# Local attention on one core: key blocks of v placed by transfers, unpadded transposes of p, a weighted sum in 64x64 quadrants

### Which function is being tuned?

```python
    def local_attention(q, k, v):            # 16 heads of 64, n = 128, WINDOW = 32
        ...
        bk2, bv2 = (look(bk), look(bv))      # a window of 32 queries sees its own 32 keys and the 32 before
        ...
        sim = jnp.einsum('bhwie,bhwje->bhwij', bq, bk2) * QK_SCALE
        sim = jnp.where(mask, -jnp.finfo(sim.dtype).max, sim)
        attn = jax.nn.softmax(sim, -1)
        out = jnp.einsum('bhwij,bhwje->bhwie', attn, bv2)
        return out.reshape(b, h, n, d)

    def attn_layer(x, Wqkv, qs, ksc, Wo):
        ...
        qkv = x @ Wqkv
        q, k, v = jnp.split(qkv, 3, -1)
        ...
        q = l2norm(q) * qs
        k = l2norm(k) * ksc
        ...
        q = q * cos * scale + rotate_half(q) * sin * scale
        k = k * cos * inv + rotate_half(k) * sin * inv
        out = local_attention(q, k, v)
        out = out.transpose(0, 2, 1, 3).reshape(b, n, INNER)
        return out @ Wo
    ...
    for i in range(DEPTH):                   # 6 layers
        x = attn_layer(shift_tokens(x), Wqkv[i], q_scale[i], k_scale[i], Wo[i]) + x
        x = ffn_layer(shift_tokens(x), ln_g[i], ln_b[i], W1[i], b1[i], W2[i], b2[i]) + x
    return x
```

### What was edited?

In the local transformer, the exponentials stay in a compact layout (`sd`: head pair, head of the pair, 64 keys), are scaled there by VectorE as before, and are transposed as they lie, in one set of four 128x128 blocks. The padded `pr`, its zeros and its transfers are gone. Four transfers a unit instead copy blocks of v to the partitions at which the quadrants need them (`vm`, `vs`). The weighted sum is 24 products of 64 rows by 64 columns, with 64, 32 and 32 moving columns for the first two, the third and the last window, into two PSUM banks, which two ScalarE copies empty. The first window takes its keys without a block of zeros. `tc`, `mx`, `den` and `rden` have two buffers each, Wo is laid out for the new order of heads, PSUM banks are reused by waiting for their last reader, the weighted sum comes one slot earlier, and the lists of all five queues are written anew (those of VectorE and TensorE are shown).

```diff
         qr = sb("qr", [P, 2, 2 * UH * DH])
         qT = sb("qT", [P, 4, P])
-        kT = sb("kT", [P, 4, WINDOW + P])
-        v1 = sb("v1", [P, 5, UH, DH])
-        mx = sb("mx", [P, 2, 4])
-        sd = sb("sd", [P, 2, 2, 4, KEYS])
-        pr = sb("pr", [P, 2, 2, 4, P])
-        prT = sb("prT", [P, 2, 4, P])
-        den = sb("den", [P, UH])
-        rden = sb("rden", [P, UH])
+        kT = sb("kT", [P, 4, P])
+        v1 = sb("v1", [P, 4, 2, 4, DH])
+        vs = sb("vs", [P, 4, 4, DH])
+        vm = sb("vm", [P, 4, 4, DH])
+        mx = sb("mx", [P, 2, 2, 4])
+        sd = sb("sd", [P, 2, 4, 2, KEYS])
+        prT = sb("prT", [P, 4, P])
+        den = sb("den", [P, 2, UH])
+        rden = sb("rden", [P, 2, UH])
...
+            def place(i):
+
+                if 0 <= i < N:
+                    v = i % 4
+                    sp.wait_ge(v_ready, i + 1)
+                    sp.dma_start(vm[0:HALF, v, :, :], v1[WINDOW:WINDOW + HALF, v, 0, :, :]).then_inc(placed[v], 16)
+                    sp.dma_start(vm[HALF:, v, :, :], v1[WINDOW:WINDOW + HALF, v, 1, :, :]).then_inc(placed[v], 16)
+                    sp.dma_start(vs[0:HALF, v, :, :], v1[HALF:, v, 0, :, :]).then_inc(placed[v], 16)
+                    sp.dma_start(vs[HALF:, v, :, :], v1[0:HALF, v, 1, :, :]).then_inc(placed[v], 16)
+
...
             def subtract(i):
                 if 2 <= i < N + 2:
                     if i >= 4:
-                        dve.wait_ge(placed[i % 2], 16 * WINDOWS * ((i - 4) // 2 + 1))
+                        dve.wait_ge(pT_done, i - 3)
                     dve.wait_ge(mx_done, i - 1)
-                    dve.tensor_tensor(sd[:, i % 2, :, :, :], scores[:, :, :, :],
-                                      mx[:, :, :].unsqueeze(3).to_broadcast([P, 2, 4, KEYS]),
+                    dve.tensor_tensor(sd[:, i % 2, :, :, :].rearrange("p c r k -> p r c k"), scores[:, :, :, :],
+                                      mx[:, i % 2, :, :].unsqueeze(3).to_broadcast([P, 2, 4, KEYS]),
                                       ALU.subtract).then_inc(sd_done, 1)
...
+            def inverse(i):
+                if 2 <= i < N + 2:
                     dve.wait_ge(den_done, i - 1)
-                    dve.reciprocal(rden[:, :], den[:, :]).then_inc(rden_done, 1)
+                    if i >= 4:
+                        dve.wait_ge(norm_done, i - 3)
+                    dve.reciprocal(rden[:, i % 2, :], den[:, i % 2, :]).then_inc(rden_done, 1)
 
             def scale(i):
                 if 2 <= i < N + 2:
                     dve.wait_ge(rden_done, i - 1)
-                    e = sd[:, i % 2, :, :, :].rearrange("p r c k -> p (r c) k")
-                    dve.tensor_tensor(e, e, rden[:, :].unsqueeze(2).to_broadcast([P, UH, KEYS]), ALU.mult)\
+                    e = sd[:, i % 2, :, :, :].rearrange("p c r k -> p (c r) k")
+                    dve.tensor_tensor(e, e, rden[:, i % 2, :].unsqueeze(2).to_broadcast([P, UH, KEYS]), ALU.mult)\
...
+            def copy_p(i):
+                if 3 <= i < N + 3:
+                    act.wait_ge(pT_done, i - 2)
+                    act.activation(prT[:, :, :], psT0[:, :, :], ACT.Copy).then_inc(pT_ready, 1)
...
-                    act.activation(v1[:, i % 5, :, :], psV[:, :].rearrange("p (n d) -> p n d", d=DH),
+                    act.activation(v1[:, i % 4, :, :, :].rearrange("p r c d -> p c r d"),
+                                   psV[:, :].rearrange("p (c r d) -> p c r d", r=2, d=DH),
                                    ACT.Copy).then_inc(v_ready, 1)
 
...
+            def copy_out0(i):
+                if 3 <= i < N + 3:
+                    w = (i - 3) % 2
+                    act.wait_ge(pv_done, i - 2)
+                    act.activation(oT[:, 4 * w:4 * w + 2, :], psV[:, 0:2 * P].rearrange("p (c q) -> p c q", c=2),
+                                   ACT.Copy).then_inc(oT0_ready, 1)
+
+            def copy_out1(i):
+                if 3 <= i < N + 3:
+                    w = (i - 3) % 2
+                    act.wait_ge(pv_done, i - 2)
+                    act.activation(oT[:, 4 * w + 2:4 * w + 4, :], psT1[:, 0:2, :], ACT.Copy).then_inc(oT1_ready, 1)
...
+            def free(bank):
+
+                if read[bank]:
+                    pe.wait_ge(*read[bank])
+
...
             def transpose_p(i):
-                if 4 <= i < N + 4:
-                    v = i % 2
-                    pe.wait_ge(placed[v], 16 * WINDOWS * ((i - 4) // 2 + 1))
+                if 3 <= i < N + 3:
+                    pe.wait_ge(norm_done, i - 2)
+                    free("t0")
                     for ch in range(4):
-                        mm = pe.transpose(psT0[:, ch, :], pr[:, v, 1, ch, :], c.ident[:, :])
-                    mm.then_inc(pT0_done, 1)
-                    for ch in range(4):
-                        mm = pe.transpose(psT1[:, ch, :], pr[:, v, 0, ch, :], c.ident[:, :])
-                    mm.then_inc(pT1_done, 1)
+                        mm = pe.transpose(psT0[:, ch, :], sd[:, (i - 3) % 2, ch, :, :].rearrange("p r k -> p (r k)"),
+                                          c.ident[:, :])
+                    mm.then_inc(pT_done, 1)
+                    read["t0"] = (pT_ready, i - 2)
...
-                if 4 <= i < N + 4:
-                    pe.wait_ge(pT0_ready, i - 3)
-                    pe.wait_ge(pT1_ready, i - 3)
-                    if i < N:
-                        pe.wait_ge(v_ready, i + 1)
-                    if i >= 5:
-                        pe.wait_ge(oT_ready, i - 4)
-                    for ch in range(4):
-                        for r in range(2):
-                            mm = pe.matmul(psV[DH * r:DH * r + DH, P * ch:P * ch + P], v1[:, (i - 4) % 5, 2 * ch + r, :],
-                                           prT[:, r, ch, :], start=True, stop=True)
+                if 3 <= i < N + 3:
+                    v = (i - 3) % 4
+                    pe.wait_ge(pT_ready, i - 2)
+                    pe.wait_ge(v_ready, i - 2)
+                    pe.wait_ge(placed[v], 64 * ((i - 3) // 4 + 1))
+                    free("v")
+                    free("t1")
+                    out = (psV[:, 0:2 * P].rearrange("p (c q) -> p c q", c=2), psT1[:, 0:2, :])
+                    first = (v1[0:HALF, v, 0, :, :], vs[HALF:, v, :, :])
+                    middle = (vm[0:HALF, v, :, :], vm[HALF:, v, :, :])
+                    last = (vs[0:HALF, v, :, :], v1[HALF:, v, 1, :, :])
+                    for h in range(2):
+                        for keys, q in ((first, slice(0, HALF)), (middle, slice(HALF, HALF + WINDOW)),
+                                        (last, slice(HALF + WINDOW, P))):
+                            for half in range(2):
+                                for r in range(2):
+                                    mm = pe.matmul(out[r][DH * half:DH * half + DH, h, q], keys[r][:, 2 * h + half, :],
+                                                   prT[DH * r:DH * r + DH, 2 * h + half, q], start=True, stop=True)
                     mm.then_inc(pv_done, 1)
+                    read["v"] = (oT0_ready, i - 2)
+                    read["t1"] = (oT1_ready, i - 2)
 
...
                         for w in range(WINDOWS):
+                            k = WINDOW * max(0, w - 1)
                             for r in range(2):
                                 rows = slice(DH * r, DH * r + DH)
                                 mm = pe.matmul(psS[WINDOW * w:WINDOW * w + WINDOW, r, KEYS * ch:KEYS * ch + KEYS],
                                                qT[rows, ch, WINDOW * w:WINDOW * w + WINDOW],
-                                               kT[rows, ch, WINDOW * w:WINDOW * w + KEYS],
+                                               kT[rows, ch, k:k + KEYS],
...
-    masked = (query < key) | (query > key + WINDOW) | (key < 0)
+    key = np.maximum(query // WINDOW - 1, 0) * WINDOW + np.arange(2 * WINDOW)[None, :]
+    masked = (query < key) | (query > key + WINDOW)
     mask = np.where(masked, f(-3.0e38), f(0.0))
...
 
             for i in range(0, SLOTS, 4):
-                add_ffn(i)
                 rotated(i)
                 maximum(i)
+                cosine(i)
+                squares(i)
+                hidden(i, 0)
                 subtract(i)
-                cosine(i)
+                moments(i)
+                rotate(i)
+                variance(i)
+                layer_norm(4 + i + 0)
+
+                hidden(i + 1, 2)
                 denominator(i)
+                rotated(i + 1)
+                inverse(i)
+                maximum(i + 1)
                 scale(i)
-                squares(i)
-                add_attention(i)
-                rotate(i)
-                layer_norm(4 + i)
-
-                maximum(i + 1)
+                hidden(i + 1, 1)
                 subtract(i + 1)
-                rotated(i + 1)
-                denominator(i + 1)
-                scale(i + 1)
-                moments(i + 1)
-                hidden(pair_at(i + 1, UP_AT), 0)
```

(244 more changed lines are left out.)

98 lines of the change are left out of this document (38 added, 60 removed).

### What does the profiler show before the change?

How to read it: one execution, slowest core, us unless ns; L and a number is a source line. 1 busy time by engine, 2 the same in 40 slices (tenths; PEclk the granted TensorE clock), 3 DMA queues, 4 the chain that set the end, 5 groups by cost and what they waited for, 6 DMA issues and landing times.

```text
span 2333.1 us, 61168 instructions
## 1 busy us (share of the span) xinstructions
PE 1999.3 (86%) x25172; PEld 1452.8 (62%) x25172; DVE 1871.6 (80%) x2875; ACT 1467.7 (63%) x2426; POOL 1196.9 (51%) x525
## 2 busy tenths in 40 slices
PE   6992553468999999999999999999999999999996
PEld 5771342336676666666666666666666767666665
DVE  6873014478998999899999989898999999899993
ACT  3550211156777777777777777777777777777772
POOL 0003223166666665656565666656566656656661
PEclk9995786689999999999999999999999999999997
DMA  1001221112211122121222112221212111111211
GB/s 42 7 4 36 88 75 44 49 28 49 51 28 30 31 51 56 28 34 24 56 45 37 28 30 43 56 39 28 34 36 62 35 30 31 30 31 30 35 29 26
DMA packets 274724, 88.92 MB, mean 38 GB/s; under 512 B 240417, under 2 KB 266402, under 8 KB 274466
## 3 DMA queue, kind: packets, MB, share of 16 engines
q1 hardware_dynamic: 272418, 81.01, 18.0%
q0 software_dynamic: 2048, 4.20, 0.6%
HBM read 29.59 MB, written 5.24 MB: 15 GB/s over the span
## 4 chain that ended last, share of the span: by engine, by line
PE 33%; DVE 16%; POOL 15%; issue 7%; ACT 5%; SPq 3%; DMA 1%; DVEq 0%; POOLq 0%; ACTq 0%
POOL d_rn L1070 9%; PE d_psQK L1445 7%; PE d_psV L1504 4%; PE d_psM L1540 4%; POOL d_ts L1062 4%; DVE d_qr L1155 3%; PE d_psS L1521 3%; ACT d_raw L1297 3%; PE d_psM L1582 3%; PE d_psT L1468 2%; PE d_psT L1491 2%; DVE d_fve L1197 2%; DVE d_tc L1163 2%; SPq L1004 2%; PE d_psT L1481 2%
## 5 line engine op out<-in xcount | busy, mean ns | idle before, releaser
L1062 POOL TENSOR_TENSOR d_ts<-d_raw,d_tab 128x1024 f32<-128x1024 f32 x192 | 457.2, 2381 | 520.9 <-ACT d_raw L1297 520.9
L1070 POOL TENSOR_TENSOR d_rn<-d_ss,d_mhalf 128x16 f32<-128x16 f32 x192 | 620.6, 3232 | 177.7 <-DVE d_ss L1171 176.2
L1445 PE MATMUL d_psQK<-d_w_qkv,d_xsT 128*128 128x512 f32 x768 | 364.2, 597 | 0.8 <-ACT d_xsT L1284 0.8
L1155 DVE SCALAR_TENSOR_TENSOR d_qr<-d_rn,d_rs 128x1024 f32<-128x1024 f32 x192 | 239.1, 1245 | 75.3 <-POOL d_rn L1070 72.8
L1308 ACT ACTIVATE d_prT<-d_psT 128x512 f32<-128x512 f32 x192 | 114.6, 597 | 265.5 <-PE d_psT L1468 265.5
L1297 ACT ACTIVATE d_raw<-d_psQK 128x1024 f32<-128x1024 f32 x192 | 195.8, 1020 | 113.0 <-PE d_psQK L1445 113.0
L1504 PE MATMUL d_psV<-d_prT,d_v 128*64 128x128 f32 x3072 | 210.4, 278 | 39.2 <-ACT d_v L1313 38.6
L1163 DVE TENSOR_TENSOR d_tc<-d_psQK,d_tab 128x1024 f32<-128x1024 f32 x192 | 234.0, 1219 | 11.5 <-ACT d_raw L1297 7.4
L1171 DVE TENSOR_REDUCE d_ss<-d_sq 128x16 f32<-128x1024 f32 x192 | 233.2, 1215 | 11.3 <-ACT d_sq L1321 7.7
L1178 DVE TENSOR_TENSOR d_rs<-d_tc,d_ts 128x1024 f32<-128x1024 f32 x192 | 235.1, 1225 | 0.0
L1445 PEld LDWEIGHTS d_psQK<-d_w_qkv,d_xsT 128*128 128x128 f32 x768 | 139.7, 192 | 121.2 <-issue 118.3
(11 more groups left out here) (184 smaller groups left out, 3795.6 us busy)
## 6 DMA issues: line engine op xcount, KB each, us to landing
d_pr<-d_sd SPq DMA_DIRECT2D x576, 64.0 KB, 2.2
d_w_qkv<-in_L_ffn_Wqkv SPq DMA_DIRECT2D x36, 256.0 KB, 3.0
d_pr<-d_sd SPq DMA_DIRECT2D x192, 32.0 KB, 2.0
b_w<-in_L_ffn_W SPq DMA_DIRECT2D x16, 256.0 KB, 3.2
d_w<-in_l_w SPq DMA_DIRECT2D x18, 192.0 KB, 2.6
d_w_o<-in_L_ffn_Wo SPq DMA_DIRECT2D x12, 256.0 KB, 3.1
d_xs<-d_Y SPq DMA_DIRECT2D x48, 64.0 KB, 2.0
d_xs<-d_Y SPq DMA_DIRECT2D x48, 56.0 KB, 2.0
```

The costliest lines, as they stand in the source:

```text
L1062: pool.tensor_tensor(ts[:, i % 2, :, :].rearrange("p (a h) d -> p a h d", a=2), raw[:, i % 2, :, :].rearrange("p (a h) d -> p a h d", a=2) ...
L1070: pool.tensor_tensor(rn[:, i % 2, :], ss[:, i % 2, :], mhalf[:, :], ALU.pow).then_inc(rn_done, 1)
L1155: dve.scalar_tensor_tensor(out=qr[:, v, :].rearrange("p (h d) -> p h d", d=DH), in0=rn[:, v, :].unsqueeze(2).to_broadcast([P, 2 * UH, DH]) ...
L1445: mm = pe.matmul(psQK[:, qk, :], xsT[:, n % 2, :], w_qkv[:, l % 2, at:at + UH * DH], start=True, stop=True)
```

### How fast was the old version?

| | us |
|---|---|
| median of 3 executions | 2336.04 (2329.91 to 2337.03) |
| profiled execution | 2334.93, span 2333.1 |
| busy: TensorE, VectorE, ScalarE, GpSimd | 1999.3 (86%), 1871.6 (80%), 1467.7 (63%), 1196.9 (51%) |

### Did it help?

The edit saved 7.8% of the run time.

| | us |
|---|---|
| before, median | 2334.61 (2329.91 to 2337.03) |
| after, median | 2152.95 (2150.69 to 2154.44) |
| ratio | 0.9223, 95% interval 0.9206 to 0.9241 |

The account below looks back on a forecast made before the run. VectorE's 8.63 us a unit was taken as the floor, with TensorE no longer limiting. Half its idle time plus 0.08 us of the addition, 0.48 us x 192 = 92 us, gave 2336 - 92 = 2244 us; range 2185 to 2315 us.

Parts of the forecast that it names:

- two nearly full engines wait for each other: Local transformer: VectorE busy 8.63 and TensorE 8.88 of 9.43 us a unit; VectorE's 0.80 us idle comes from queue waits.
- TensorE's saved work: Local transformer unit: four transposes fewer (0.60 us) and a shorter weighted sum lower TensorE by about 1.04 us.
- VectorE's arithmetic stays, so its 8.63 us a unit is the floor: Local transformer unit: VectorE's arithmetic is unchanged, so its busy 8.63 us bounds the unit's time from below.
- The forecast of 0.48 us a unit: Expected gain per unit: half of VectorE's idle time plus 0.08 us of the 128x2 addition; 92 us over 192 units.
- the row of 1405 ns: VectorE's 128x2 addition, 0.35 us a unit in all, may get shorter; 0.08 us of it was expected to go.
- TensorE stops being a limit: Local transformer unit: TensorE falls by about 1.04 us to 7.84 us and no longer limits.
- the weighted sum in 64x64 quadrants: TensorE's weighted sum, 48 records at the scores' rate of 13.6 ns, falls from 1.09 to 0.65 us a unit.
- the transposes: Four of eight transposes of p leave each unit: 0.60 us of TensorE and one ScalarE copy of 0.59 us.
- Half of VectorE's idle time: Of VectorE's 0.80 us idle a unit, half goes; the new order partly covers waits for norms (18.8 us) and exponential (7.2 us).
- The strongest way to a slower time: All five queues reordered: one more 0.59 us wait a unit, nothing gained, costs 113 us, giving 2449 us; slower 0.11.

### Why was the prediction wrong?

The direction was right, and so was the reading that two nearly full engines wait for each other. The size was wrong by a factor of two, and three steps failed.

**The main cause of the gain is the order of the five lists, with the buffers, the bank waits and the shorter path of p that go with it, and not TensorE's saved work.** With the four transposes of p done twice in each unit of the kernel after, so that there are as many as before, it took 2186.7 us against 2337 before: 150 of some 184 us stay. TensorE's other saving, the 0.14 us a unit of the weighted sum, was not put back; by that figure it is 27 us of these at most (0.14 x 192, an estimate). The transposes and their ScalarE copy left out of the kernel before saved 28 us only. What the shorter path of p is worth alone was not run: in the kernel before no engine was seen waiting for the transfers that place p, but they stand in one queue ahead of the transfers of xs, the feed-forward part's input, and that queue (SPq) has 3% of the chain that ended last, and 0% after.

**"VectorE's arithmetic stays, so its 8.63 us a unit is the floor" failed.** Busy time was taken for work. VectorE's busy time fell to 7.92 us a unit with the same arithmetic, and the unit's whole time, 8.55 us, now lies below that floor. The forecast of 0.48 us a unit was 0.40 us of VectorE's idle time and 0.08 us of busy time; measured are 0.17 us of idle time (0.80 to 0.63) and 0.71 us of busy time. Part of the 8.63 us was delay inside an instruction: the 128x2 addition of the feed-forward part took 1405 ns on average (1.83 us in a case where GpSimd's 128x1024 product was running, and the two ended 0.02 us apart), and 161 ns after. That is 0.30 us a unit. The prediction saw the row of 1405 ns, called it 0.35 us a unit, and credited 0.08 us. Moved alone in the kernel before, the addition saved 33 us. Another part was the small gap between an instruction and the neighbour whose result it needs, against a small overlap between independent neighbours: with the softmax's dependent instructions put together again, the kernel after took 2180.96 us, 28 us more. Added up one by one, VectorE's instructions take about 0.41 us a unit less than before; the other 0.30 us of the 0.71 is that they overlap more.

**"TensorE stops being a limit" failed.** The forecast was 7.84 us a unit; it is busy 8.27 us of 8.55, and 65% of the chain that ended last is TensorE's (33% before). One term was mis-sized: the weighted sum in 64x64 quadrants takes 0.95 us a unit and not 0.65 (1.09 before), since its 48 records cost 19.8 ns each where the scores' cost 13.6. The other, the transposes, was right as busy time (p's take 0.62 us a unit, and 1.26 before), but busy time is not time of the kernel: putting four back raised TensorE's busy time by 0.27 us a unit and cost 34/192 = 0.18 us.

**Half of VectorE's idle time was expected to go, mainly through the norms; about a fifth went.** VectorE's wait for GpSimd's inverse norms did go, from 18.8 to 0.0 us in 500 us. But it was worth little by itself: with that power cut to 1.01 us in the kernel before (the addition moved as well), the time fell by only 18 us more, because other waits took its place. The three parts, addition, norms and transposes, made 2244.3 us under the old lists. The remaining 91 us came only with the rest of the change as a whole; how they divide among the order of the five queues, the second buffers, the path of p and the weighted sum stays open.

**The strongest way to a slower time was real, but not here.** A hand-written order of VectorE's list, under the other old lists, took 2543.13 us. An order alone can move this kernel by 9%; that the new ones fit was not to be read from a list of its instructions, and a forecast of half the idle time was a guess.

The parts do not add up, which fits engines that bind in turn. The same transposes were worth 28 us alone, 15 us with the addition moved, 41 us with the norms' wait gone too, and 34 us in the new kernel.

### What carries over to other kernels?

Before a busy time is called a floor, look for instructions whose mean is far above what their size takes (128x2 in 1405 ns) and for dependent neighbours: both are order, and order can be changed. Where two engines are both above 90% busy and each waits for the other, one saving alone returns a fraction (28 of some 60 us of TensorE's busy time here), so a change that fits all lists to each other can be worth more than the sum of its parts. A list is changed with all the lists that feed it: one rewriting of VectorE's alone cost 206 us.

### What did the runs show of the hardware?

A small VectorE instruction can be held until a GpSimd elementwise product ends, and the delay is counted as its busy time. In the kernel before with VectorE's list rewritten by hand (2543.13 us) the scaling, with both its inputs in SBUF, was held as well (1.50 us in place of about 0.69), though it ended 0.54 us behind the product:

```profile
1232.98 2.37 POOL L1062 TENSOR_TENSOR d_ts<-d_raw,d_tab 128x1024 f32<-128x1024 f32 x1 [4.96 <-ACT d_raw L1309]
...
1234.39 1.50 DVE L1150 TENSOR_TENSOR d_sd<-d_sd,d_rden 128x512 f32<-128x512 f32 x1
1235.81 1.21 DVE L1166 TENSOR_TENSOR d_tc<-d_psQK,d_tab 128x1024 f32<-128x1024 f32 x1
```

GpSimd's power did not hold VectorE in the same way: in the kernel after, the rotation's sum and the addition ran beside it in 1.19 and 0.16 us. But VectorE's instructions with two inputs in SBUF held the power. In the kernel before it took 2.90 us where it started ahead of the rotation's sum, and 3.81 us where the sum had started 0.16 us earlier:

```profile
1230.65 2.90 POOL L1070 TENSOR_TENSOR d_rn<-d_ss,d_mhalf 128x16 f32<-128x16 f32 x1 [1.76 <-DVE d_ss L1171]
1230.69 1.26 DVE L1178 TENSOR_TENSOR d_rs<-d_tc,d_ts 128x1024 f32<-128x1024 f32 x1
...
1242.10 1.21 DVE L1178 TENSOR_TENSOR d_rs<-d_tc,d_ts 128x1024 f32<-128x1024 f32 x1
1242.26 3.81 POOL L1070 TENSOR_TENSOR d_rn<-d_ss,d_mhalf 128x16 f32<-128x16 f32 x1 [1.95 <-DVE d_ss L1171]
```

So a part of the norms' wait was of VectorE's own making. In 500 us of the kernel before, all 13 powers that started inside a rotation's sum took 3.81 us and all 13 that started inside a scaling 3.28 us; the mean was 3216 ns. In the kernel after no power started inside either, and the mean is 2899 ns.
